# Another order of the step loop, and gate biases written into PSUM by ScalarE from the third pair on

## The chip, the cores and the metric

The kernel runs on one core of a Trainium2 chip. The metric is the device time of one execution in microseconds, as the median of several runs. Beside it there is one execution under the hardware profiler, which gives a span (first to last instruction) and the rows shown below. The engines are TensorE (PE; its weight loads are PEld), VectorE (DVE), ScalarE (ACT), GpSimd (POOL) and SyncE (SP), each with a queue of its own that is worked through in order. They wait for each other by semaphores.

## The reference

The input x has 64 sequences of 32 steps with 128 features; cond has 64 rows of 128. Four layers are added to x one after the other: an attention over the 32 steps, an LSTM (L1), a plain recurrence with tanh (L2) and a second LSTM (L3). The state h of all three starts from cond.

```python
# L1 and L3 (LSTM), per step t
a = x[:, t] @ Wx + b + prev_h @ Wh          # 4 gates of 128
i, f, o = sigmoid(a[:, :H]), sigmoid(a[:, H:2*H]), sigmoid(a[:, 2*H:3*H])
g = tanh(a[:, 3*H:])
c = f * c + i * g
h = o * tanh(c)
# L2
h = tanh(h @ Wh + x[:, t] @ Wx + b)
# the whole
x = x + attention(cond, x)
x = x + L1(x, cond);  x = x + L2(x, cond);  x = x + L3(x, cond)
```

## The kernel before

Features lie on the 128 partitions, and the 64 sequences are the columns: a gate of one step is a tile of 128x64. The attention comes first, in four chunks, and ends with `x_run`, the running x of shape (128, 32 steps, 64). Then the three recurrences run as a staircase. Step t of L2 needs x after L1, and step t of L3 needs x after L2, so L2 runs about two steps and L3 three steps behind L1. The loop goes over pairs of steps (`k`; `a` is the even step, `b` the odd one). A program of fixed order is written out for each engine; nothing schedules at run time but the semaphores.

One LSTM step makes this round:

- TensorE adds three parts into a PSUM bank that holds the four gates of a pair (L1: banks 0 and 1 in turn, L3: banks 2 and 3; L2: banks 4 and 5). They are the bias (`bias_half`, L741, two products of 96x256 bf16 per pair, which open the bank with start=True), the product of x with Wx (`gates_from_x`, L747, f32, both steps of the pair at once; the profile counts two matmuls for each) and the recurrent product. The latter is split into f16 parts: `high_product` (L756, eight products with `hhi`) and `low_product` (L762, four products with `hlo`, the rest of h). The last low product releases ScalarE.
- ScalarE: sigmoid of i and f (L322, 128x128), tanh of g (L324), sigmoid of o (L329), and later tanh of c (`tanh_c`, L336).
- VectorE: `cell_terms` (ig_fc, L572), `cell` (c, L576), `hidden` (hhi, L581, and h, L584), `hidden_low` (hlo, L597).

c and g lie in PSUM bank 7 for L1 and bank 6 for L3. L2 has one product of x (`rnn_x`, L791), two high and one low product, two tanh on ScalarE (h2 by L342, h2hi by L345), and on VectorE `rnn_split` (h2lo, L588) and `sum2` (x after L2, L592). POOL adds the h of a pair to x_run for L1 (L223) and for L3 (L228); `rnn_x` waits for the former. SP stores each finished pair.

`keep_clock` (L806) issues matmuls of 128x512 on zeros that no one reads. The loop has four of them in its first pair and 5, 4 and 8 in the last one (`FIRST_TURN`, `LAST_TURNS`). In the first pair VectorE also makes the low parts of the weights of L3 and L2 (L471) and adds the residual of the later steps (`residual`, L436).

## Time and profile before

| | |
|---|---|
| median of 3 runs | 122.95 us (122.83 to 123.44) |
| the profiled execution | 122.79 us, span 120.9 us |
| busy, share of the span | PE 92%, PEld 75%, DVE 75%, ACT 59%, POOL 20% |
| chain that ended last | DVE 50%, PE 20%, ACT 18%, issue 6%, DMA 4% |
| loop of the recurrences | from about 29 us to the last sum at 118.3 us |

A time "start, length" of a row is in microseconds from the start of the span. Operations of one engine overlap in their pipeline, so what counts for a queue is the distance from one start to the next, which is shorter than the length. A matmul of 128x64 lasts 0.19 us but the next one starts 0.03 us later.

### The profile page before, as it was taken

What the parts mean: (1) busy time and instruction counts of PE and PEld (TensorE: products, weight loads), DVE (VectorE), ACT (ScalarE), POOL (GpSimd) and SP (SyncE); (2) the same over time, 40 slices, a digit from 0 to 9 for tenths busy, and PEclk for the clock granted to TensorE, in tenths of its full rate; (3) what the DMA queues carried; (4) which work ended last, traced back from release to release, by engine and by line L of the source; (5) the groups of instructions that cost most, each with busy time, mean ns of one, the idle gap of its engine ahead of it and who ended that gap; (6) DMA issues with size and microseconds to landing.
All of it is one profiled execution on the core that took longest, in us unless ns stands there. A gap on an engine that the chain in (4) does not pass through costs nothing.

```text
span 120.9 us, 3946 instructions
## 1 busy us (share of the span) xinstructions
PE 111.6 (92%) x1485; PEld 90.2 (75%) x1485; DVE 90.6 (75%) x452; ACT 70.8 (59%) x347; POOL 24.3 (20%) x53
## 2 busy tenths in 40 slices
PE   6699999998969999999999999999999999989960
PEld 2244468886959888898988989889898988967620
DVE  0027799993897898889889798898888888896451
ACT  4048659752265675756766576675856766564330
POOL 7843700000101113031120311113031120311110
PEclk9999999999999999999999999999999999999998
DMA  2992600000000000010000000010010010000000
GB/s 66 268 368 74 197 9 8 0 0 0 0 0 5 3 22 27 0 30 0 22 26 2 24 5 22 0 30 22 0 27 0 22 30 0 27 0 24 9 12 22
DMA packets 3934, 4.24 MB, mean 35 GB/s; under 512 B 620, under 2 KB 3020, under 8 KB 3916
## 3 DMA queue, kind: packets, MB, share of 16 engines
q1 hardware_dynamic: 3772, 3.87, 10.4%
q8 instruction: 11, 0.18, 0.7%
q10 hardware_dynamic: 144, 0.13, 0.3%
q14 instruction: 7, 0.06, 0.2%
HBM read 2.90 MB, written 1.05 MB: 33 GB/s over the span
## 4 chain that ended last, share of the span: by engine, by line
DVE 50%; PE 20%; ACT 18%; issue 6%; DMA 4%
DVE ig_fc L572 13%; ACT bank L336 10%; DVE hlo L597 9%; DVE bank L576 8%; DVE hhi L581 5%; PE bank L747 5%; PE bank L664 5%; ACT bank L324 4%; ACT gates L322 4%; DMA wqk<-wqk_in 4%; PE bank L806 4%; DVE probT L431 4%; DVE h L584 3%; DVE x_run L436 3%; PE bank L756 2%
## 5 line engine op out<-in xcount | busy, mean ns | idle before, releaser
L747 PE MATMUL bank<-x_run,WXs 128*128 128x128 f32 x256 | 45.5, 296 | 1.1 <-DVE x_run L436 0.6
L747 PEld LDWEIGHTS bank<-x_run,WXs 128*128 128x128 f32 x256 | 34.6, 192 | 3.3 <-DVE x_run L592 1.1
L336 ACT ACTIVATE bank<-bank 128x64 f32<-128x64 f32 x64 | 13.3, 208 | 23.7 <-DVE bank L576 23.1
L322 ACT ACTIVATE gates<-bank 128x128 f32<-128x128 f32 x64 | 17.7, 276 | 11.4 <-PE bank L762 8.3
L572 DVE TENSOR_TENSOR ig_fc<-gates,bank 128x128 f32<-128x128 f32 x64 | 18.4, 288 | 6.4 <-ACT bank L324 5.0
L756 PE MATMUL bank<-hhi,WHhi 128*128 128x64 f16 x248 | 22.8, 193 | 0.1
L756 PE MATMUL bank<-hhi,WHlo 128*128 128x64 f16 x248 | 22.7, 193 | 0.0
L581 DVE TENSOR_TENSOR hhi<-gates,bank 128x64 f16<-128x64 f32 x62 | 13.8, 222 | 9.2 <-ACT bank L336 4.7
L756 PEld LDWEIGHTS bank<-hhi,WHhi 128*128 128x128 f16 x248 | 19.0, 98 | 1.8 <-DVE hhi L581 1.3
L762 PE MATMUL bank<-hlo,WHhi 128*128 128x64 f16 x248 | 17.7, 194 | 1.1 <-DVE hlo L597 0.2
L756 PEld LDWEIGHTS bank<-hhi,WHlo 128*128 128x128 f16 x248 | 16.9, 98 | 0.5
L228 POOL TENSOR_TENSOR x_run<-x_run,h 128x128 f32<-128x128 f32 x15 | 6.8, 456 | 49.6 <-DVE h L584 49.6
L762 PEld LDWEIGHTS bank<-hlo,WHhi 128*128 128x128 f16 x248 | 13.1, 98 | 4.5 <-DVE hlo L597 2.9
L597 DVE TENSOR_TENSOR hlo<-h,hhi 128x64 f16<-128x64 f32 x62 | 15.7, 254 | 0.7
L741 PE MATMUL bank<-gate_cols,gate_bias 96*128 96x256 bf16 x64 | 15.1, 274 | 0.0
L576 DVE TENSOR_TENSOR bank<-ig_fc 128x64 f32<-128x64 f32 x64 | 14.6, 228 | 0.8
L223 POOL TENSOR_TENSOR x_run<-x_run,h 128x128 f32<-128x128 f32 x16 | 7.9, 491 | 35.1 <-DVE h L584 35.1
L324 ACT ACTIVATE bank<-bank 128x64 f32<-128x64 f32 x64 | 14.2, 223 | 0.0
L584 DVE TENSOR_TENSOR h<-gates,bank 128x64 f32<-128x64 f32 x64 | 13.7, 214 | 0.5 <-ACT bank L336 0.5
L329 ACT ACTIVATE gates<-bank 128x64 f32<-128x64 f32 x64 | 13.7, 215 | 0.0
L806 PE MATMUL bank<-warm 128*128 128x512 bf16 x30 | 8.7, 433 | 1.0 <-DVE warm L382 1.0
L664 PE MATMUL bank<-xT,wqk 128*128 128x512 f32 x16 | 7.9, 614 | 0.9 <-DMA wqk<-wqk_in 0.9
(106 smaller groups left out, 163.6 us busy)
## 6 DMA issues: line engine op xcount, KB each, us to landing
xT<-xT_in SPq DMA_DIRECT2D x4, 256.0 KB, 6.0
out<-x_run SPq DMA_DIRECT2D x16, 64.0 KB, 1.6
WH<-wh_in SPq DMA_DIRECT2D x1, 576.0 KB, 6.4
WX<-wx_in SPq DMA_DIRECT2D x1, 576.0 KB, 5.1
wv<-wv_in SPq DMA_DIRECT2D x1, 256.0 KB, 4.5
gb_in<-gate_bias_in SPq DMA_DIRECT2D x1, 144.0 KB, 6.8
small<-small_in SPq DMA_DIRECT2D x1, 130.5 KB, 4.3
wqk<-wqk_in ACTq DMA_DIRECT2D x1, 128.0 KB, 4.5
```

The lines of the kernel that those rows point to most:

```text
L322: nc.scalar.activation(L.gates[:, 0:2, :], pair_cols(bk, 0, 2, s), ACT.Sigmoid, scale=unscale).then_inc(L.if_r, 1)
L324: nc.scalar.activation(L.g.unsqueeze(1), pair_cols(bk, 3, 4, s), ACT.Tanh, scale=unscale).then_inc(L.g_r, 1)
L336: nc.scalar.activation(L.tc, L.c, ACT.Tanh).then_inc(L.tc_r, 1)
L572: nc.vector.tensor_tensor(L.igfc[:, :, :], L.gates[:, 0:2, :], L.g_and_c, ALU.mult).then_inc(L.igfc_r, 1)
L576: nc.vector.tensor_tensor(L.c, L.igfc[:, 0, :], L.igfc[:, 1, :], ALU.add).then_inc(L.c_r, 1)
L581: nc.vector.tensor_tensor(L.hhi[:, :], L.gates[:, 2, :], L.tc, ALU.mult).then_inc(L.hhi_r, 1)
L584: nc.vector.tensor_tensor(L.h[:, t % 4, :], L.gates[:, 2, :], L.tc, ALU.mult).then_inc(L.h_r, 1)
L597: nc.vector.tensor_tensor(L.hlo[:, :], L.h[:, t % 4, :], L.hhi[:, :], ALU.subtract).then_inc(L.hlo_r, 1)
L741: mm(bank[L.banks[p % 2]][:, 2 * half * PB:(2 * half + 2) * PB], gate_bias[:, L.bias, :], gate_cols[:, g, :].rearrange("r g n -> r (g n)") ...
L747: last = mm(bank[L.banks[p % 2]][:, g * PB:(g + 1) * PB], WXs[:, L.w0 + g, :], x_of(p), start=False, stop=False, skip_group_check=True)
L756: mm(ps(g), part[:, w + g, :], hhi[:, :], start=False, stop=False, skip_group_check=True)
L762: last = mm(ps(g), WHhi[:, w + g, :], hlo[:, :], start=False, stop=True, skip_group_check=True)
```

## The change

Two things change.

The order of all three loops is new. Every helper now returns at once where its step is out of range, and one body is written for all pairs. On VectorE `hidden` is split into `hidden_high` (hhi) and `hidden` (h), and the operations of L1 and L3 alternate. L3's x products stand in one block behind L1's odd step. POOL's sums keep their order.

From the third pair on (p >= 2) the gate biases of L1 and L3 are no longer products of TensorE. ScalarE writes them into the bank by `bias`, two ACTIVATEs (Copy) of 128x256 per pair and layer, from nine scaled columns (`bias_scaled`) that VectorE makes once (`scaled_bias_columns`) from nine more columns of the small input. The x products then add to what stands in the bank, and `x_products` waits for `bias_r`. Pairs 0 and 1 keep the products. L2 keeps its bias product (`rnn_bias`). The last three groups of `keep_clock` become one of six, between the last two steps of L3, and the four of the first pair go.

```diff
-    FIRST_TURN, LAST_TURNS = 4, (5, 4, 8)
+    LAST_TURN = 6
...
+            def bias(L, p, half):
+
+                if not 2 <= p < NP:
+                    return
+                if p == 2 and half == 0:
+                    act.wait_ge(bias_ready, 1)
+                if half == 0:
+                    act.wait_ge(L.if_r, 2 * p - 2)
+                else:
+                    act.wait_ge(L.o_r, 2 * p - 2)
+                g0 = L.w0 + 2 * half
+                nc.scalar.activation(bank[L.banks[p % 2]][:, 2 * half * PB:(2 * half + 2) * PB].rearrange("p (g n) -> p g n", g=2),
+                                     bias_scaled[:, g0:g0 + 2].unsqueeze(2).to_broadcast([D, 2, PB]),
+                                     ACT.Copy).then_inc(L.bias_r, 1)
...
+            for k in range(-2, NP + 2):
+                a = 2 * k
+                tanh_c(L1, a)
+                bias(L3, k - 1, 1)
+                rnn(a - 1)
+                i_f(L3, a - 3)
+                g(L3, a - 3)
+                o(L3, a - 3)
+                rnn_high(a - 1)
+                i_f(L1, a + 1)
+                g(L1, a + 1)
+                o(L1, a + 1)
+                tanh_c(L3, a - 3)
+                bias(L3, k, 0)
+                bias(L1, k + 2, 0)
+                tanh_c(L1, a + 1)
+                bias(L1, k + 2, 1)
+                i_f(L3, a - 2)
+                g(L3, a - 2)
+                o(L3, a - 2)
+                i_f(L1, a + 2)
+                g(L1, a + 2)
+                tanh_c(L3, a - 2)
+                rnn(a)
+                rnn_high(a)
+                o(L1, a + 2)
...
+            def scaled_bias_columns():
+                dve.wait_ge(ld_small, 16)
+                nc.vector.tensor_scalar(bias_scaled[:, :], bias_columns, upf[:, 0:1].bitcast(f32), None,
+                                        ALU.mult).then_inc(bias_ready, 1)
...
+            for k in range(0, NP + 3):
+                a = 2 * k
+                hidden_low(L3, a - 5)
+                hidden_high(L1, a - 1)
+                hidden(L1, a - 1)
+                hidden_low(L1, a - 1)
+                if k == 1:
+                    residual(2, slice(EARLY, S), x1_ready)
+                cell_terms(L3, a - 4)
+                cell(L3, a - 4)
+                cell_terms(L1, a)
+                hidden_high(L3, a - 4)
+                cell(L1, a)
+                hidden(L3, a - 4)
+                rnn_split(a - 2)
+                hidden_low(L3, a - 4)
+                hidden_high(L1, a)
+                hidden(L1, a)
+                hidden_low(L1, a)
                 if k == 0:
                     weights_low(1)
                 if k == 1:
                     residual(3, slice(EARLY, S), x1_ready)
...
+                sum2(a - 1)
+                sum2(a - 2)
+                cell_terms(L3, a - 3)
+                cell(L3, a - 3)
+                rnn_split(a - 1)
+                cell_terms(L1, a + 1)
+                hidden_high(L3, a - 3)
+                cell(L1, a + 1)
+                hidden(L3, a - 3)
...
+            for k in range(-1, NP + 3):
+                a = 2 * k
...
+                rnn_high(a - 3)
+                next_rnn_bias(k - 1)
+                rnn_low(a - 3)
+                lstm_low(L3, a - 5)
+                lstm_high(L1, a - 1)
+                lstm_low(L1, a - 1)
+                x_products(L1, k, (1,))
+                if k - 2 == 1:
+                    second_bias(L3)
+                x_products(L3, k - 2, (0, 2, 1, 3,))
+                lstm_high(L3, a - 4)
+                lstm_low(L3, a - 4)
+                if a - 4 == S - 2:
+                    keep_clock(LAST_TURN, END_BANK)
...
+                lstm_high(L1, a)
+                lstm_low(L1, a)
+                rnn_high(a - 2)
+                rnn_x(k - 1)
+                rnn_low(a - 2)
+                if k + 1 == 1:
+                    second_bias(L1)
+                x_products(L1, k + 1, (0, 2, 3,))
+                lstm_high(L3, a - 3)
```

What stands in a row on each engine, in the steady part of the loop:

VectorE before, from L1's odd step into L3's: the cell of a layer, its hhi, h and hlo, then the other layer. Names end in the layer's number, bank 7 is c of L1, bank 6 c of L3.

```order
L572 TENSOR_TENSOR ig_fc1<-gates1,bank7 128x128
L597 TENSOR_TENSOR hlo3<-h3,hhi3 128x64
L576 TENSOR_TENSOR bank7<-ig_fc1 128x64
L581 TENSOR_TENSOR hhi1<-gates1,bank7 128x64
L584 TENSOR_TENSOR h1<-gates1,bank7 128x64
L597 TENSOR_TENSOR hlo1<-h1,hhi1 128x64
L572 TENSOR_TENSOR ig_fc3<-gates3,bank6 128x128
L576 TENSOR_TENSOR bank6<-ig_fc3 128x64
L588 TENSOR_TENSOR h2lo<-h2,h2hi 128x64
L581 TENSOR_TENSOR hhi3<-gates3,bank6 128x64
L584 TENSOR_TENSOR h3<-gates3,bank6 128x64
```

VectorE now, around an even step of both:

```order
L609 TENSOR_TENSOR ig_fc3<-gates3,bank6 128x128
L615 TENSOR_TENSOR bank6<-ig_fc3 128x64
L609 TENSOR_TENSOR ig_fc1<-gates1,bank7 128x128
L621 TENSOR_TENSOR hhi3<-gates3,bank6 128x64
L615 TENSOR_TENSOR bank7<-ig_fc1 128x64
L629 TENSOR_TENSOR h3<-gates3,bank6 128x64
L635 TENSOR_TENSOR h2lo<-h2,h2hi 128x64
L648 TENSOR_TENSOR hlo3<-h3,hhi3 128x64
L621 TENSOR_TENSOR hhi1<-gates1,bank7 128x64
L629 TENSOR_TENSOR h1<-gates1,bank7 128x64
L648 TENSOR_TENSOR hlo1<-h1,hhi1 128x64
```

Between hhi and hlo of L3 there stand now c of L1, h of L3 and h2lo, and hhi of L3 stands between ig_fc and c of L1.

ScalarE before, with tanh of c as the row from bank 7 to bank 7 (L1) or bank 6 to bank 6 (L3):

```order
L336 ACTIVATE bank7<-bank7 128x64
L322 ACTIVATE gates3<-bank2 128x128
L324 ACTIVATE bank6<-bank2 128x64
L329 ACTIVATE gates3<-bank2 128x64
L336 ACTIVATE bank6<-bank6 128x64
L322 ACTIVATE gates1<-bank0 128x128
L324 ACTIVATE bank7<-bank0 128x64
L342 ACTIVATE h2<-bank5 128x64
L329 ACTIVATE gates1<-bank0 128x64
L345 ACTIVATE h2hi<-bank5 128x64
L336 ACTIVATE bank7<-bank7 128x64
```

ScalarE now, from a tanh of c of L3; L355 is the bias write:

```order
L366 ACTIVATE bank6<-bank6 128x64
L355 ACTIVATE bank2<-bias_scaled 128x256
L355 ACTIVATE bank0<-bias_scaled 128x256
L366 ACTIVATE bank7<-bank7 128x64
L355 ACTIVATE bank0<-bias_scaled 128x256
L325 ACTIVATE gates3<-bank3 128x128
L334 ACTIVATE bank6<-bank3 128x64
L341 ACTIVATE gates3<-bank3 128x64
L325 ACTIVATE gates1<-bank1 128x128
L334 ACTIVATE bank7<-bank1 128x64
L366 ACTIVATE bank6<-bank6 128x64
L374 ACTIVATE h2<-bank4 128x64
```

Three bias writes stand around L1's tanh of c (the fourth, L3's second half, comes after L1's next tanh of c), and L3's gates and L1's gates follow each other with no tanh of c between them.

TensorE before, from the last high product of L1's odd step to L3's first; L741 is a bias product of 128x256:

```order
L756 MATMUL bank1<-hhi1,WHlo 128x64
L741 MATMUL bank0<-gate_cols,gate_bias 128x256
L762 MATMUL bank1<-hlo1,WHhi 128x64 x4
L747 MATMUL bank0<-x_run,WXs 128x128
L791 MATMUL bank4<-x_run,WXs 128x128
L756 MATMUL bank4<-h2hi,WHhi 128x64
L756 MATMUL bank4<-h2hi,WHlo 128x64
L762 MATMUL bank4<-h2lo,WHhi 128x64
L741 MATMUL bank0<-gate_cols,gate_bias 128x256
L741 MATMUL bank2<-gate_cols,gate_bias 128x256
L756 MATMUL bank3<-hhi3,WHhi 128x64
```

TensorE now, after L1's even step, and then after L1's odd step:

```order
L799 MATMUL bank0<-hlo1,WHhi 128x64 x4
L793 MATMUL bank5<-h2hi,WHhi 128x64
L793 MATMUL bank5<-h2hi,WHlo 128x64
L838 MATMUL bank5<-x_run,WXs 128x128
L799 MATMUL bank5<-h2lo,WHhi 128x64
L784 MATMUL bank1<-x_run,WXs 128x128 x3
L793 MATMUL bank2<-hhi3,WHhi 128x64
```

```order
L799 MATMUL bank0<-hlo1,WHhi 128x64 x4
L784 MATMUL bank1<-x_run,WXs 128x128
L784 MATMUL bank3<-x_run,WXs 128x128 x4
L793 MATMUL bank3<-hhi3,WHhi 128x64
L793 MATMUL bank3<-hhi3,WHlo 128x64
```

The rows of L741 are gone. L1's other three x products and L3's high products follow `rnn_x` (L838) directly, and L3's four x products stand in one block ahead of its high products.

## Rows read from the trace of the kernel before

**Rows 1.** Page: busy time of each engine; granted clock in 40 slices.

```profile
PE 111.6 (92%) x1485; PEld 90.2 (75%) x1485; DVE 90.6 (75%) x452; ACT 70.8 (59%) x347; POOL 24.3 (20%) x53
...
PEclk9999999999999999999999999999999999999998
```

**Rows 2.** In order of time, L1 step 0: start, length, engine, line, operation.

```profile
29.12 0.29 DVE L572 TENSOR_TENSOR ig_fc<-gates,bank 128x128 f32<-128x128 f32 x1 [1.74 <-ACT bank L324]
...
29.45 0.23 DVE L576 TENSOR_TENSOR bank<-ig_fc 128x64 f32<-128x64 f32 x1
...
29.71 0.21 ACT L336 ACTIVATE bank<-bank 128x64 f32<-128x64 f32 x1 [0.48 <-DVE bank L576]
...
29.95 0.22 DVE L581 TENSOR_TENSOR hhi<-gates,bank 128x64 f16<-128x64 f32 x1 [0.27 <-ACT bank L336]
...
30.09 0.21 DVE L584 TENSOR_TENSOR h<-gates,bank 128x64 f32<-128x64 f32 x1
...
30.34 0.22 DVE L597 TENSOR_TENSOR hlo<-h,hhi 128x64 f16<-128x64 f32 x1
...
30.62 0.29 PE L762 MATMUL bank<-hlo,WHhi 128*128 128x64 f16 x4
...
30.95 0.28 ACT L322 ACTIVATE gates<-bank 128x128 f32<-128x128 f32 x1 [1.03 <-PE bank L762]
...
31.12 0.22 ACT L324 ACTIVATE bank<-bank 128x64 f32<-128x64 f32 x1
...
31.27 0.22 ACT L329 ACTIVATE gates<-bank 128x64 f32<-128x64 f32 x1
...
31.37 0.29 DVE L572 TENSOR_TENSOR ig_fc<-gates,bank 128x128 f32<-128x128 f32 x1
```

**Rows 3.** In order of time, VectorE, steady part and its ends.

```profile
38.72 0.29 DVE L572 TENSOR_TENSOR ig_fc<-gates,bank 128x128 f32<-128x128 f32 x1
...
72.17 0.29 DVE L572 TENSOR_TENSOR ig_fc<-gates,bank 128x128 f32<-128x128 f32 x1
...
72.38 0.36 DVE L597 TENSOR_TENSOR hlo<-h,hhi 128x64 f16<-128x64 f32 x1
...
72.67 0.22 DVE L576 TENSOR_TENSOR bank<-ig_fc 128x64 f32<-128x64 f32 x1
...
105.87 0.29 DVE L572 TENSOR_TENSOR ig_fc<-gates,bank 128x128 f32<-128x128 f32 x1
```

**Rows 4.** In order of time, ScalarE, tanh of c, then gates.

```profile
74.33 0.21 ACT L336 ACTIVATE bank<-bank 128x64 f32<-128x64 f32 x1 [0.48 <-DVE bank L576]
74.45 0.27 ACT L322 ACTIVATE gates<-bank 128x128 f32<-128x128 f32 x1
```

**Rows 5.** In order of time, POOL, a sum of L3.

```profile
72.21 0.45 POOL L228 TENSOR_TENSOR x_run<-x_run,h 128x128 f32<-128x128 f32 x1 [3.29 <-DVE h L584]
```

**Rows 6.** In order of time, TensorE: two bias products, high product.

```profile
69.61 0.39 PE L741 MATMUL bank<-gate_cols,gate_bias 96*128 96x256 bf16 x2
69.83 0.19 PE L756 MATMUL bank<-hhi,WHhi 128*128 128x64 f16 x1
```

**Rows 7.** In order of time, ScalarE: a copy of 512 columns.

```profile
17.53 0.60 ACT L266 ACTIVATE v_tok<-bank 128x512 f32<-128x512 f32 x1 [1.11 <-PE bank L681]
```

**Rows 8.** In order of time, the tail: VectorE, POOL and TensorE.

```profile
109.33 0.22 DVE L584 TENSOR_TENSOR h<-gates,bank 128x64 f32<-128x64 f32 x1 [0.27 <-ACT bank L336]
...
109.63 0.46 POOL L223 TENSOR_TENSOR x_run<-x_run,h 128x128 f32<-128x128 f32 x1 [0.80 <-DVE h L584]
...
112.90 0.94 PE L747 MATMUL bank<-x_run,WXs 128*128 128x128 f32 x6
...
113.67 0.19 PE L756 MATMUL bank<-hhi,WHhi 128*128 128x64 f16 x1
...
113.90 0.47 PE L747 MATMUL bank<-x_run,WXs 128*128 128x128 f32 x2
...
118.28 0.23 DVE L647 TENSOR_TENSOR x_run<-x_run,h 128x64 f32<-128x64 f32 x1
```

More of the change, by code:

```diff
@@ L60, in attention_then_stacked_recurrences @@
         v_tok = sb("v_tok", [P, NG, D])
-        small = sb("small", [P, 2 * B + 5 + D])
+        small = sb("small", [P, 2 * B + 5 + D + NW])
         condT = small[:, 0:B]
@@ L65, in attention_then_stacked_recurrences @@
         bv_row = small[0:1, 2 * B + 5:2 * B + 5 + D]
+        bias_columns = small[:, 2 * B + 5 + D:2 * B + 5 + D + NW]
         wqk = sb("wqk", [D, 2, D])
@@ L229, in sum3 @@
                                         ALU.add).then_inc(L3.sum_r, 1)
-            for k in range(NP + 2):
-                if 2 <= k <= NP:
+            for k in range(NP + 1):
+                if 0 <= k - 2 < NP - 1:
                     sum3(k - 2)
@@ L334, in tanh_c @@
             def tanh_c(L, t):
+                if not 0 <= t < S:
+                    return
                 act.wait_ge(L.c_r, t + 1)
@@ L338, in rnn @@
             def rnn(t):
+                if not 0 <= t < S:
+                    return
                 act.wait_ge(pre2, t + 1)
@@ L568, in cell_terms @@
             def cell_terms(L, t):
+                if not 0 <= t < S:
+                    return
                 dve.wait_ge(L.g_r, t + 1)
@@ L586, in rnn_split @@
             def rnn_split(t):
+                if not 0 <= t < S - 1:
+                    return
                 dve.wait_ge(h2hi_r, t + 1)
@@ L590, in sum2 @@
             def sum2(t):
+                if not 0 <= t < S:
+                    return
                 dve.wait_ge(h2_r, t + 1)
@@ L797, in rnn_high, with second_bias, next_rnn_bias, x_products @@
             def rnn_high(t):
+                if not 0 < t < S:
+                    return
+                if t == 1:
+                    pe.wait_ge(wlo_ready, len(W_PARTS))
                 high_product(rnn_columns(t), W2, h2hi, h2hi_r, t, (0,))
             def rnn_low(t):
+                if not 0 < t < S:
+                    return
                 low_product(rnn_columns(t), W2, h2lo, h2lo_r, t, (0,)).then_inc(pre2, 1)
+            def second_bias(L):
+                if L is L3:
+                    pe.wait_ge(x1_ready, NC)
+                bias_half(L, 1, 0)
+                bias_half(L, 1, 1)
+            def next_rnn_bias(p):
+                if 0 < p < NP:
+                    if p == 1:
+                        pe.wait_ge(x1_ready, NC - 1)
+                    rnn_bias(p)
+            def x_products(L, p, gates):
+                if 2 <= p < NP:
+                    pe.wait_ge(L.bias_r, 2 * p - 2)
+                if L is L1 and 0 < p < NP:
+                    gates_from_x(L, p, gates)
+                if L is L3 and 0 <= p < NP:
+                    pe.wait_ge(sum2_r, 2 * p + 2)
+                    last = gates_from_x(L, p, gates)
+                    if p == 0 and gates[-1] == LAST_X3:
+                        last.then_inc(L.pre, 1)
             def keep_clock(n, spare):
```

194 lines of the change are left out of this document (47 added, 147 removed).

## The prediction

> **What bounds the kernel now.** I read the page's busy shares first, then the stretch from 29 to 120 us in order of time. TensorE is busy for 92% of the span and VectorE for 75% [rows 1], but a busy TensorE only says that its pipeline is never empty. So I looked for a step of the recurrence with nothing beside it. There is one at the start, step 0 of L1 [rows 2]: ig_fc at 29.12, c at 29.45, tanh of c at 29.71, hhi 29.95, h 30.09, hlo 30.34, low products 30.62, sigmoid of i and f 30.95, tanh of g 31.12, next ig_fc 31.37. From start to start that is 0.33 + 0.26 + 0.24 + 0.14 + 0.25 + 0.28 + 0.33 + 0.17 + 0.25 = 2.25 us. I call it the bare step. Two of them, 4.50 us, are the least that a pair can take, since L1, L2 and L3 each need the step before.
>
> The loop takes more: L1's ig_fc of step 4 stands at 38.72 and that of step 30 at 105.87 [rows 3], so 13 pairs took 67.15, 5.165 each. The 0.665 over the bare 4.50 is what the three layers cost each other in the in-order queues. One piece is seen directly: hlo of L3 at 72.38 lasts 0.36 instead of 0.22, while POOL's sum runs from 72.21 to 72.66 [rows 2, 3, 5], and L1's c waits behind it. The bound is therefore the order of the work on VectorE, ScalarE and TensorE together. No engine's total is the bound: a change of order can reach the 0.665 and no more.
>
> **Spacing of the queues.** The order only matters through how soon the next instruction of an engine starts. VectorE: 0.21 after an ig_fc [rows 3], 0.14 after a 64-column operation, as from hhi to h [rows 2], 0.25 where the next reads its result. ScalarE: 0.17 after i and f, 0.15 after g [rows 2], 0.12 after a tanh of c [rows 4]. TensorE: two bias products 0.22 [rows 6]; three f32 products of x 0.77, the eight high products 0.23 [rows 8].
>
> **The new order, steady part.** I walked one pair with these spacings, with 0 at L1's ig_fc of its even step. L3 is the longer chain. Between its hhi and its hlo VectorE now has L1's c, L3's h and L2's h2lo: 4 x 0.14 = 0.56 where the bare step has 0.39, so +0.17. In the other half there are c of L1 and h: 0.14 + 0.14 + 0.25 = 0.53, +0.14. I find nothing else in front of L3: its gates come ahead of L1's on ScalarE, and its tanh of c finds the engine free (wanted at 2.45; the o of L1 ahead of it ends its slot at 2.44). So the pair takes 4.50 + 0.31 = **4.81 us**. L1 has to fit in the same 4.81. It is late by 0.09 at c (behind hhi of L3), 0.06 at hhi (behind hlo of L3), about 0.04 at its ig_fc, 0.05 at the second c and 0.04 at the second tanh of c: 0.28, inside the 0.31. Before, VectorE served the cells one after another; now each layer's operations stand in the other's waits, and that is the gain.
>
> **The biases.** Removed from TensorE: four products of 256 columns a pair, 4 x 0.11 = 0.44. They are not on the chain by themselves, but the new order needs the room. The five x products in one row (5 x 0.26 = 1.28, from about 1.77) and L3's high products (0.23) end at 3.3, and L3's low products are wanted at 3.5. Added on ScalarE: four ACTIVATEs of 128x256 a pair. The trace has none. From below: 128 columns last 0.28 and are followed after 0.17 [rows 2]; 512 columns last 0.60 [rows 7], so a column costs 0.32 / 384 = 0.00083, and 256 columns last 0.39 and hold the queue for 0.17 + 0.11 = 0.28. From above: 0.39, no overlap with the next at all. A gain in itself is excluded, as it is added work on a queue that the chains use. I take 0.28, because it follows the slope of the same operation. Two of the four stand between L3's and L1's tanh of c: 0.12 + 0.56 = 0.68 after the former, where L1 wants 0.64. That is the 0.04 above. Up to 0.32 each costs nothing, since L1 has slack; at 0.39 each the pair takes 2 x 0.07 = 0.14 more, 1.8 us in all. The other two stand in gaps of ScalarE (0.80 to 1.08 with its next work at 1.33; 3.25 to 3.53 with L3's gates at 3.82). VectorE's scaling of nine bias columns stands in the chain of the start: one more small operation, at the 0.14 spacing less something, 0.10.
>
> **L2 and POOL.** rnn_x waits for POOL's sum of L1. It starts 0.30 after h and lasts 0.46 [rows 8], so rnn_x can go 0.8 after h. Behind it TensorE has three x products, L3's high products and L2's three small ones, about 1.4 together, and L3's low products must start 2.4 after that h. Slack 0.1 to 0.2: no cost, but little cover. On ScalarE L2's two tanh and the o of L1 stand behind the same wait, with 0.16 to spare.
>
> **The ends.** Start: four bare steps from 29.12 would put ig_fc of step 4 at 38.12; before it is at 38.72. The new order waits in step 2 (both late residual sums and L2's first operations stand ahead of the next ig_fc, 0.2) and for the bias columns (0.1): 38.4, gain 0.3, bounds 38.1 to 38.9. The last two L1 steps, to h of step 31, take 3.46 before (105.87 to 109.33) and 2.46 + 1.05 = 3.51 now: -0.05. Tail, from that h to the last sum: 118.28 - 109.33 = 8.95 before. Now the x products of the last pair can start after 0.80 (POOL) + L2's two steps, at 2.99 instead of 3.57 (112.90): L2's first step no longer waits behind five warming products. The rest takes 5.53 where it took 5.38, as L3's step 29 ends later than the x products: 0.43 gained.
>
> **Sum.** 13 x (5.165 - 4.81) = 4.62; + 0.30 - 0.05 + 0.43 = 5.30. The profiled execution took 122.79 (span 120.9, 1.89 outside it), so 117.5. It lies 0.16 below the median of 122.95, less than I can resolve. **Forecast 117.5 us**, its own range 116.0 to 118.8 (a pair of 4.70 to 4.91). Chance 0.62.
>
> **Rivals.**
> (a) VectorE's neighbour and dearer ScalarE writes, 0.17. The 0.36 of hlo against 0.22 [rows 2, 3] shows what a sum on POOL does to an operation that starts inside it. In my walk both hlo that follow h by 0.25 start 0.05 ahead of POOL (which starts 0.30 after h), and L1's second hlo starts 0.04 after POOL's sum of L3 has ended. If one or two fall inside, or a bias write holds the queue for 0.39, a pair takes 4.95 to 5.09: 119.3 to 121.1. The Trainium skill, "SBUF — State Buffer", section "Who interferes with whom", says that a VectorE instruction with two inputs in SBUF contends with a GpSimd instruction that reads SBUF, and that issue order decides who waits. By that rule hlo and h2lo are at risk and hhi, h and c, with an operand in PSUM, are not; the 0.36 agrees, and so does hhi's even 0.22.
> (b) The clock, 0.08. 17 of the warming products in the last pairs become 6, and the four at the first turn go. All slices but the last read 9, full speed [rows 1], with those products in place. If the clock falls to 1.2 GHz in the thinner tail (TensorE has some 0.8 us of work in 2.4 before the last x products), the x products cost 1.0 more and the high and low products 0.5: 119.0. With the start as well, 120.5. The Trainium skill, "TensorE: Matmul & The Clock Gate", section "What's actually happening", says that the throttled state is the default and activity releases it, which speaks for this rival; the trace of before cannot refute it.
> (c) Slower than before, 0.06. The loop closes through POOL: h of L1, sum, rnn_x, and behind it on TensorE L3's products and on ScalarE o and tanh of c of L1. It decides once rnn_x comes more than about 0.15 late; each 0.1 beyond that costs 1.3 us, and from 0.5 late the kernel is slower than now. At 0.6 late: 4.81 + 0.45 = 5.26 a pair, 123.4. Against it: POOL has one sum of 0.46 at a time and no queue in front of it.
> (d) No change, 0.02: L3's chain meets a wait of 0.35 that I have missed, 122.
> (e) Better than the forecast's range, 0.05: my spacings, some twenty to a pair and each read to 0.01 or 0.02, add up too long, and a pair takes 4.65: 115.4.
>
> **The numbers.** Range 116.0 to 120.3: it leaves out (e), (c), (d) and the upper end of (a) and (b), some 0.18. By over 0.5% (0.6 us, about what a measurement of this kernel can tell from no change): faster 0.91 (forecast, (e), (a), nearly all of (b)), same 0.03, slower 0.06.
>
> **What would show it.** In the new trace: ig_fc of L1 at equal steps 4.81 apart for two; c of L1 between hhi and h of L3; ACTIVATEs of 256 columns with the next start 0.28 later; hlo at 0.22 everywhere; TensorE at about 85% by its spacing and a clock of 9 to the end; rnn_x not the last thing that L3's low products wait for. A pair above 4.95, or tanh of c of L1 waiting behind a bias write by more than 0.1, would make the forecast wrong.

## The result, and the profile after

The two kernels were timed in turn on one chip: before 122.89 us (median of 4 runs, 122.59 to 123.44), after **118.27 us** (median of 4, 117.83 to 120.58). The ratio is 0.961, with a 95% interval of 0.956 to 0.965. Run again in rounds with the first three experiments, the changed kernel took 118.35 (6 runs, 117.54 to 121.47) against 123.06, ratio 0.961 [0.958, 0.965].

The first profiled execution of the changed kernel took 120.58. It begins step 0 of L1 at 32.16 instead of 29.13, with slower projection products at the start (733 ns instead of 613 in the mean of 16). From there to the last sum it takes 83.77, and 83.71 in the execution shown below. Some executions of every kernel are some 3 us longer, in three profiles by such a late start; the medians include them, the ratios do not, and profiles are compared from L1's step 0 on.

The rows from here to the experiments are of an execution of the changed kernel that took 117.54. The page: engines, granted clock in 40 slices.

```profile
PE 103.9 (90%) x1414; PEld 84.4 (73%) x1414; DVE 89.6 (78%) x453; ACT 85.1 (74%) x403; POOL 24.9 (22%) x53
...
PEclk9999999999999999999999999999999999999996
```

Against [rows 1] ScalarE went from 59% to 74%, TensorE from 92% to 90%, and the clock reads 9 up to the last slice (6 where it was 8). The gain has to be looked for in the distances between the steps. VectorE in order of time (start, length, engine, line, operation) over one pair, from L3's even ig_fc to the next one:

```profile
66.50 0.29 DVE L609 TENSOR_TENSOR ig_fc<-gates,bank 128x128 f32<-128x128 f32 x1 [0.23 <-ACT bank L334]
66.83 0.23 DVE L615 TENSOR_TENSOR bank<-ig_fc 128x64 f32<-128x64 f32 x1
67.08 0.29 DVE L609 TENSOR_TENSOR ig_fc<-gates,bank 128x128 f32<-128x128 f32 x1
67.33 0.22 DVE L621 TENSOR_TENSOR hhi<-gates,bank 128x64 f16<-128x64 f32 x1
67.47 0.23 DVE L615 TENSOR_TENSOR bank<-ig_fc 128x64 f32<-128x64 f32 x1
67.61 0.21 DVE L629 TENSOR_TENSOR h<-gates,bank 128x64 f32<-128x64 f32 x1
67.74 0.22 DVE L635 TENSOR_TENSOR h2lo<-h,h2hi 128x64 f16<-128x64 f32 x1
67.88 0.22 DVE L648 TENSOR_TENSOR hlo<-h,hhi 128x64 f16<-128x64 f32 x1
...
68.90 0.29 DVE L609 TENSOR_TENSOR ig_fc<-gates,bank 128x128 f32<-128x128 f32 x1
...
69.73 0.22 DVE L621 TENSOR_TENSOR hhi<-gates,bank 128x64 f16<-128x64 f32 x1
...
70.25 0.23 DVE L648 TENSOR_TENSOR hlo<-h,hhi 128x64 f16<-128x64 f32 x1
...
71.29 0.29 DVE L609 TENSOR_TENSOR ig_fc<-gates,bank 128x128 f32<-128x128 f32 x1 [0.24 <-ACT bank L334]
```

Rows 66.50, 66.83, 67.33, 67.61 and 67.88 are L3's ig_fc, c, hhi, h and hlo, rows 67.08 and 67.47 are L1's ig_fc and c, 67.74 is L2's h2lo. 71.29 - 66.50 = 4.79: this is the new pair, where [rows 3] gave 5.165. L3's chain, piece by piece, from this view of both kernels (before: ig_fc of L3 at 68.57, 70.94 and 73.74):

| piece of L3's chain, even and odd step | bare [rows 2] | before | after |
|---|---|---|---|
| ig_fc to c | 0.33 + 0.33 | 0.33 + 0.34 | 0.33 + 0.32 |
| c to hhi (ScalarE between) | 0.50 + 0.50 | 0.50 + 0.50 | 0.50 + 0.51 |
| hhi to hlo | 0.39 + 0.39 | 0.51 + 0.60 | 0.55 + 0.52 |
| hlo to the next ig_fc (TensorE, ScalarE) | 1.03 + 1.03 | 1.03 + 1.36 | 1.02 + 1.04 |
| pair | 4.50 | 5.17 | 4.79 |

Most of what was gained is the wait behind hlo. Its 1.36 in the kernel before can be read on TensorE, here L3's x products (L747) before and behind its high products (not shown), and then its low products (L762):

```profile
71.69 0.49 PE L747 MATMUL bank<-x_run,WXs 128*128 128x128 f32 x2
...
72.69 0.47 PE L747 MATMUL bank<-x_run,WXs 128*128 128x128 f32 x2
73.00 0.28 PE L762 MATMUL bank<-hlo,WHhi 128*128 128x64 f16 x4
```

hlo began at 72.38 and lasted 0.36 [rows 3], 0.14 more than elsewhere, but it was over at 72.74. The low products stood behind the x product: they started 0.62 after hlo instead of 0.28. So in L3's own chain the order on TensorE was the longer wait, and the longer hlo was hidden under it; what it delayed was c of L1, which stands behind it on VectorE. In the new order the x products stand in a block ahead of the high products, and no hlo falls inside a sum of POOL. What is left over the bare step stands between hhi and hlo. The distances of the pairs on L1's ig_fc are 4.78 to 4.82 in ten of the 13 pairs; the first is 4.74, and two are 4.93 and 4.95. From step 4 (38.28) to step 30 (100.75) the 13 pairs take 62.47, 4.805 each.

Next come three views of the changed kernel: ScalarE from tanh of c of L3 to tanh of c of L1; TensorE (the block of x products, L3's first high product, its low products); POOL (sum of L3, sum of L1):

```profile
69.49 0.21 ACT L366 ACTIVATE bank<-bank 128x64 f32<-128x64 f32 x1
69.61 0.68 ACT L355 ACTIVATE bank<-bias_scaled 128x256 f32<-128x256 f32 x2
70.22 0.19 ACT L366 ACTIVATE bank<-bank 128x64 f32<-128x64 f32 x1
```

```profile
68.80 1.42 PE L784 MATMUL bank<-x_run,WXs 128*128 128x128 f32 x10
70.06 0.19 PE L793 MATMUL bank<-hhi,WHhi 128*128 128x64 f16 x1
...
70.54 0.29 PE L799 MATMUL bank<-hlo,WHhi 128*128 128x64 f16 x4
```

```profile
70.30 0.49 POOL L232 TENSOR_TENSOR x_run<-x_run,h 128x128 f32<-128x128 f32 x1 [3.71 <-DVE h L629]
70.87 0.49 POOL L227 TENSOR_TENSOR x_run<-x_run,h 128x128 f32<-128x128 f32 x1
```

The two bias writes hold ScalarE from 69.61 to 70.22, 0.305 each. TensorE starts L3's low products (70.54) 0.29 after hlo (70.25), with its block of x products long over (the high products before it begin at 70.06). POOL's sum of L1 starts 0.08 after its sum of L3 has ended. No hlo is lengthened: all 62 last 0.22 to 0.23, while before one per pair lasted 0.36 [rows 3].

### The profile page after: what moved, and what is told of

Read it like the earlier page. It is cut to its first block, busy times and chain, and to the rows that moved or that the text cites. A ratio compares the mean times of both kernels' runs of the same rounds, so it can differ in the third digit from the quotient of the medians.

```text
span 118.6 us, 3931 instructions
## 1 busy us (share of the span) xinstructions
PE 106.4 (90%) x1414; PEld 85.1 (72%) x1414; DVE 90.0 (76%) x453; ACT 85.1 (72%) x403; POOL 24.8 (21%) x53
## 4 chain that ended last, share of the span: by engine, by line
DVE 60%; PE 21%; ACT 7%; issue 5%; DMA 4%
DVE ig_fc L609 12%; DVE bank L615 11%; DVE hlo L648 6%; PE bank L799 5%; PE bank L784 5%; PE bank L701 5%; DVE h L629 5%; DVE hhi L621 5%; DMA wqk<-wqk_in 4%; ACT gates L325 4%; DVE x_run L641 4%; DVE probT L460 4%; DVE h2lo L635 3%; DVE x_run L465 3%; PE bank L793 3%
## 5 line engine op out<-in xcount | busy, mean ns | idle before, releaser
L784 PE MATMUL bank<-x_run,WXs 128*128 128x128 f32 x256 | 37.4, 287 | 1.5 <-DVE x_run L641 0.9
L784 PEld LDWEIGHTS bank<-x_run,WXs 128*128 128x128 f32 x256 | 31.9, 191 | 2.3 <-issue 1.6
L355 ACT ACTIVATE bank<-bias_scaled 128x256 f32<-128x256 f32 x56 | 20.5, 382 | 0.0
L793 PEld LDWEIGHTS bank<-hhi,WHhi 128*128 128x128 f16 x248 | 17.1, 98 | 3.8 <-DVE hhi L621 3.4
L232 POOL TENSOR_TENSOR x_run<-x_run,h 128x128 f32<-128x128 f32 x15 | 7.4, 494 | 56.1 <-DVE h L629 56.1
L799 PEld LDWEIGHTS bank<-hlo,WHhi 128*128 128x128 f16 x248 | 10.7, 97 | 6.8 <-DVE hlo L648 3.2
L648 DVE TENSOR_TENSOR hlo<-h,hhi 128x64 f16<-128x64 f32 x62 | 13.8, 223 | 1.6
L341 ACT ACTIVATE gates<-bank 128x64 f32<-128x64 f32 x64 | 14.3, 223 | 0.0
L227 POOL TENSOR_TENSOR x_run<-x_run,h 128x128 f32<-128x128 f32 x16 | 7.8, 490 | 26.7 <-DVE h L629 25.7
L701 PE MATMUL bank<-xT,wqk 128*128 128x512 f32 x16 | 9.7, 733 | 0.6 <-DMA wqk<-wqk_in 0.6
L374 ACT ACTIVATE h<-bank 128x64 f32<-128x64 f32 x32 | 7.1, 222 | 2.3 <-PE bank L799 1.2
```

Source lines behind the costliest of these rows:

```text
L341: nc.scalar.activation(L.gates[:, 2:3, :], pair_cols(bk, 2, 3, s), ACT.Sigmoid, scale=unscale).then_inc(L.o_r, 1)
L355: nc.scalar.activation(bank[L.banks[p % 2]][:, 2 * half * PB:(2 * half + 2) * PB].rearrange("p (g n) -> p g n", g=2), bias_scaled[:, g0:g0 ...
L648: nc.vector.tensor_tensor(L.hlo[:, :], L.h[:, t % 4, :], L.hhi[:, :], ALU.subtract).then_inc(L.hlo_r, 1)
L701: mm(bank[qk_bank(c, which)][:, :], wqk[:, which, :], xT[:, cols], start=True, stop=True).then_inc(done, 1)
L784: last = mm(bank[L.banks[p % 2]][:, g * PB:(g + 1) * PB], WXs[:, L.w0 + g, :], x_of(p), start=False, stop=False, skip_group_check=True)
L793: mm(ps(g), part[:, w + g, :], hhi[:, :], start=False, stop=False, skip_group_check=True)
```

## The experiments

All are edits of the changed kernel unless said otherwise. "Pair" is the usual distance of L1's ig_fc from one even step to the next in the profiled execution; a whole pair counts 13 times.

**1. The changed kernel again.**

> The changed kernel without an edit, for a second profile of it. In the first profile the first ig_fc of L1 stood at 32.16, 3.0 later than before, while from there on a pair took 4.79. My theory: the loop is the change, and the 3.0 belong to that execution's start (its first projection products took 3.75 for four where before they took 1.96), so here ig_fc of step 0 stands at 29.2 to 29.4, a pair takes 4.79, the last sum stands at about 112.9, and the median is 117.8 to 118.3. Rival: the changed kernel starts later by its nature (nine more columns loaded, one more operation); then ig_fc of step 0 stands at 30 or later again.

118.35 us, as told above; step 0 at 29.13, last sum at 112.84. The rival is out: nothing in the changed kernel makes it start late.

**2. The new order alone.** All four bias products per pair go back to TensorE: L3's two ahead of its x products, L1's two behind the low products of its even step. ScalarE writes none, and VectorE's scaling of the bias columns goes. The warming products stay as in the changed kernel, six in the last pair, so they count as part of the order here.

```diff
-                bias(L3, k - 1, 1)
...
-                bias(L3, k, 0)
-                bias(L1, k + 2, 0)
...
-                bias(L1, k + 2, 1)
...
-                if 2 <= p < NP:
-                    pe.wait_ge(L.bias_r, 2 * p - 2)
+                if L is L3 and 2 <= p < NP:
+                    bias_half(L, p, 0)
+                    bias_half(L, p, 1)
...
+                if 2 <= k + 1 < NP:
+                    bias_half(L1, k + 1, 0)
+                    bias_half(L1, k + 1, 1)
```

> The new order, but the gate biases of all pairs stay products of TensorE: those of L3 right ahead of its x products, those of L1 right behind the low products of its even step. My theory (the order is the gain, by VectorE's and ScalarE's queues): the bias products of L3 fall into TensorE's slack of about 0.25 a pair, and those of L1 (0.22) into an idle stretch of 0.14 ahead of rnn_x, so a pair takes 4.83 to 4.90 instead of 4.79, and the kernel 118.3 to 119.4. Rival (relief of TensorE is the gain): a pair goes back to 5.1 or more, 122.

117.92 us (6 runs, 117.19 to 120.79), ratio to before 0.957 [0.953, 0.961]. TensorE: L3's bias products, its first high product, its low products:

```profile
69.25 0.38 PE L773 MATMUL bank<-gate_cols,gate_bias 96*128 96x256 bf16 x2
...
70.36 0.19 PE L788 MATMUL bank<-hhi,WHhi 128*128 128x64 f16 x1
...
70.68 0.29 PE L794 MATMUL bank<-hlo,WHhi 128*128 128x64 f16 x4
```

The pair is 4.78, as with the biases on ScalarE. I had expected 4.83 to 4.90, so this missed on the good side. The two bias products (69.25) lengthen the block, and L3's high products start at 70.36, but hlo is not there before 70.40, so the low products still start 0.28 after it. TensorE had the room all along. So the order is the whole gain, and moving the biases gives nothing on top. Nor did the scaling of the bias columns cost anything visible: L1's first four steps take 9.15 here as well, and step 0 stands at 29.33, no earlier than with it.

**3. The biases alone.** The kernel before with `bias` on ScalarE (L3's first half and L1's first half ahead of a tanh of c each, the other two ahead of L3's tanh of c) and without the products from the third pair on; its order is otherwise the old one.

> The old order, with the gate biases from the third pair on written by ScalarE, in its idle stretches ahead of three of the four tanh of c. My theory: of the four bias products only one stood on the chain, the 0.11 ahead of the low products of L1's odd step; a pair takes 5.03 to 5.15 instead of 5.165, and the kernel 121.0 to 122.8. Rival (relief of TensorE is the gain): a pair takes 4.8, 118.

122.95 us (12 runs), ratio 1.000 [0.998, 1.002]; pair 5.164, no change at all, where I had expected a small gain. Odd step of L1 in this kernel: hlo, TensorE's low products, ScalarE's tanh of c of L3, i and f of L1:

```profile
73.74 0.23 DVE L629 TENSOR_TENSOR hlo<-h,hhi 128x64 f16<-128x64 f32 x1
...
74.12 0.28 PE L794 MATMUL bank<-hlo,WHhi 128*128 128x64 f16 x4
...
74.53 0.20 ACT L356 ACTIVATE bank<-bank 128x64 f32<-128x64 f32 x1
74.64 0.28 ACT L325 ACTIVATE gates<-bank 128x128 f32<-128x128 f32 x1
```

The low products come 0.38 after hlo instead of 0.50, as I expected, since a bias product no longer stands ahead of them. But i and f start at 74.64, 0.52 later, where it was 0.40 before (low products at 74.05, i and f at 74.45): they wait behind tanh of c of L3 on ScalarE, as in [rows 4]. The time of that bias product had been hidden under this other wait.

**4. No warming products in the last pair.** `LAST_TURN` from 6 to 0.

> The changed kernel without its last six warming products. My theory: the loop and the last x products run at full clock without them, and only the twelve recurrent products of the last step could be slower: 0 to 0.4 us more than the changed kernel. Rival (the clock is at stake in the tail): 0.5 us more or above, with the granted clock below 1.0 before the last products.

118.28 us, ratio 0.962 [0.957, 0.967], not to be told from the changed kernel. The tail (ig_fc of L1's step 31 to the last sum) is 9.77 instead of 9.62. The products do hold the clock: without them TensorE was busy for 0.08 of the window from 109.2 to 110.2, the granted clock then read 0.66 and in the next two windows of 1 us 0.50, and L3's last low products took 0.40 instead of 0.29. With them it read 1.00 up to the last product. So they are worth about 0.15.

**5. Every bias write twice.**

```diff
+        spare = sb("spare", [P, 56, 2 * PB])
+        turn = [0]
...
+                nc.scalar.activation(spare[:, turn[0], :].rearrange("p (g n) -> p g n", g=2),
+                                     bias_scaled[:, g0:g0 + 2].unsqueeze(2).to_broadcast([D, 2, PB]),
+                                     ACT.Copy)
+                turn[0] += 1
```

> The changed kernel with every bias write of ScalarE followed by a second, useless one of the same 256 columns into a spare tile in SBUF; the output is unchanged. It prices ScalarE's queue by itself. Theory A (the two writes between L3's and L1's second tanh of c all but fill the room: in the changed kernel the tanh starts 0.09 after its input): four writes at about 0.31 stand there, so 0.61 more, minus nothing to spare: 0.45 to 0.6 per pair of steps, some 13 pairs, so 124 to 126. Theory B (ScalarE's writes are hidden and what little they cost lies elsewhere, since taking them all away gave only 0.03 per pair): under 0.2 per pair, below 121.

127.62 us, ratio to before 1.040 [1.036, 1.044]; pair 5.54. Theory A's cause, but dearer than I had it (0.45 to 0.6 a pair). ScalarE, the first of the four writes behind tanh of c of L3 and the tanh of c of L1, and VectorE's hhi of L1:

```profile
68.56 0.41 ACT L357 ACTIVATE spare<-bias_scaled 128x256 f32<-128x256 f32 x1
...
69.78 0.18 ACT L372 ACTIVATE bank<-bank 128x64 f32<-128x64 f32 x1
...
69.99 0.22 DVE L627 TENSOR_TENSOR hhi<-gates,bank 128x64 f16<-128x64 f32 x1 [0.57 <-ACT bank L372]
```

Four writes hold the queue for 1.22, which is 0.61 more than the two of the changed kernel, and VectorE stands idle for 0.57. The other 0.15 of the 0.76 I did not trace to a place; the two writes elsewhere in the pair are doubled too, and I had taken those as free. So the writes of the change fit, but with next to nothing to spare: the first four cost 0.00 per pair, the next four 0.76.

**6. One bias write moved from before to behind L1's tanh of c.**

```diff
                 bias(L3, k, 0)
-                bias(L1, k + 2, 0)
                 tanh_c(L1, a + 1)
+                bias(L1, k + 2, 0)
```

> The changed kernel with one of the two bias writes between L3's and L1's second tanh of c moved behind L1's, so that this tanh no longer waits 0.09 for ScalarE's queue. It tells where the 0.03 per pair went that biases on ScalarE cost against the order alone (4.811 against 4.783). Theory A (it is this wait): 4.78 per pair, 117.9 to 118.2. Rival B (it is elsewhere, or the two writes that now stand ahead of L3's gates make L3 late): 4.81 to 4.90, 118.3 to 119.5.

118.22 us, ratio 0.962 [0.957, 0.966], pair 4.78. Rival B as to the cause: L1's tanh of c no longer waits, and nothing is gained, as L1 is not the longer chain. The mean of 4.811 (pairs from step 6 on) against 4.783 in experiment 2, of which I asked where it is, lies in two single pairs: in both profiles of the changed kernel and in that of experiment 4 they are 4.93 or 4.94 (steps 10 to 12 of L1) and 4.95 (28 to 30), here 4.88 and 5.00, and with all biases on TensorE there is none. That is 0.3 us in all. In the first of them both h2lo on VectorE (0.27 behind h instead of 0.13) and i and f of L3 on ScalarE (0.22 behind L2's tanh instead of 0.15) start late with nothing shown that they wait for. I can't say why; this stays open.

**7. h and hlo of L3 ahead of c of L1 and h2lo.** In both halves:

```diff
                 hidden_high(L3, a - 4)
-                cell(L1, a)
                 hidden(L3, a - 4)
-                rnn_split(a - 2)
+                cell(L1, a)
                 hidden_low(L3, a - 4)
+                rnn_split(a - 2)
```

> The changed kernel with VectorE's order inside both halves changed back in one respect: h of L3 and its low part stand ahead of c of L1 and of the split of the plain recurrence. It tests the term of 0.17 plus 0.14 that the prediction charged to L3's chain for three operations in its way. Theory A (L1's chain is as long as L3's by now, so what L3's gains L1's loses: its c comes 0.14 later in each half): 4.84 to 4.90 per pair against 4.80, 118.7 to 119.5. Rival B (L3's chain alone sets the pair, as the prediction's sum has it, so that taking its 0.24 away from each pair is a gain): 4.55 per pair, about 115.

118.52 us, ratio 0.965 [0.962, 0.969]; pair 4.83, span 116.2 against 115.5. Theory A in kind, just under its range: hlo of L3 now comes 0.40 after hhi, but the gain does not arrive. VectorE in an even half (ig_fc, hhi and hlo of L3, and its next ig_fc):

```profile
66.41 0.29 DVE L609 TENSOR_TENSOR ig_fc<-gates,bank 128x128 f32<-128x128 f32 x1
...
67.37 0.21 DVE L621 TENSOR_TENSOR hhi<-gates,bank 128x64 f16<-128x64 f32 x1
...
67.77 0.21 DVE L648 TENSOR_TENSOR hlo<-h,hhi 128x64 f16<-128x64 f32 x1
...
68.96 0.29 DVE L609 TENSOR_TENSOR ig_fc<-gates,bank 128x128 f32<-128x128 f32 x1
```

hhi waits behind L1's ig_fc, which comes late by now (66.41 to 67.37 is 0.96 instead of 0.83), and from hlo to the next ig_fc there is 1.19 instead of 1.02, for the reason of the next experiment. In the odd half, where no h2lo is in play, hlo's gain arrives. L1 is now the longer chain: its c stands 0.46 and 0.51 behind its ig_fc instead of 0.39 and 0.37, each time behind h of L3.

**8. The new order alone, with h2lo behind hlo of L3** (experiment 2 with the last two lines of the edit just shown, and no other). I hoped that it would be faster than both.

> The new order with all bias products on TensorE, and with the even step's low part of L3 ahead of the split of the plain recurrence, so that L3's chain loses 0.14 of its 0.31 and nothing else is put later than L2's split. It looks for a version that beats the changed kernel. Theory A (L1's chain, with some 0.28 of waits of its own, takes over at once): 4.76 to 4.79 per pair against 4.783 with the order alone, 117.6 to 118.0. Rival B (L3's chain alone sets the pair): 4.65, about 116.2. Rival C (the split is wanted as soon, since the plain recurrence is near the chain): 4.85, about 118.8.

119.70 us, ratio 0.974 [0.970, 0.977]; pair 4.93. Rival C, and worse than its 4.85. VectorE's hhi, hlo and h2lo and TensorE's low products of L2 and L3, first in experiment 2, then here:

```profile
67.48 0.22 DVE L616 TENSOR_TENSOR hhi<-gates,bank 128x64 f16<-128x64 f32 x1
...
67.89 0.22 DVE L630 TENSOR_TENSOR h2lo<-h,h2hi 128x64 f16<-128x64 f32 x1
68.02 0.22 DVE L643 TENSOR_TENSOR hlo<-h,hhi 128x64 f16<-128x64 f32 x1
...
69.05 0.29 DVE L604 TENSOR_TENSOR ig_fc<-gates,bank 128x128 f32<-128x128 f32 x1
...
68.26 0.19 PE L794 MATMUL bank<-h2lo,WHhi 128*128 128x64 f16 x1
68.30 0.29 PE L794 MATMUL bank<-hlo,WHhi 128*128 128x64 f16 x4
```

```profile
68.19 0.22 DVE L616 TENSOR_TENSOR hhi<-gates,bank 128x64 f16<-128x64 f32 x1
...
68.72 0.23 DVE L643 TENSOR_TENSOR hlo<-h,hhi 128x64 f16<-128x64 f32 x1
68.86 0.22 DVE L630 TENSOR_TENSOR h2lo<-h,h2hi 128x64 f16<-128x64 f32 x1
...
69.92 0.29 DVE L604 TENSOR_TENSOR ig_fc<-gates,bank 128x128 f32<-128x128 f32 x1
...
69.13 0.20 PE L794 MATMUL bank<-h2lo,WHhi 128*128 128x64 f16 x1
69.17 0.28 PE L794 MATMUL bank<-hlo,WHhi 128*128 128x64 f16 x4
```

hlo came 0.54 after hhi, and comes 0.53 after it now: it has to be 0.25 behind h in any case, and h2lo had stood in that gap for nothing. But TensorE has L2's low product ahead of L3's, so L3's low products are 0.45 behind their hlo instead of 0.28, and hhi to the next ig_fc is 1.73 instead of 1.57.

**9. One more small operation ahead of hlo of L3.** A sum of 128x64 of VectorE, once per pair.

```diff
+                    nc.vector.tensor_tensor(spare[:, :], xT[:, 0:B], xT[:, 0:B], ALU.add)
```

> The changed kernel with one useless sum of 128 x 64 on VectorE ahead of the even step's low part of L3, once per pair (14 pairs). It measures what one more operation costs at the very place where the change put the split of the plain recurrence. Theory A (the place is on the chain): its start-to-start distance of 0.14 in full, 4.94 per pair, 119.9 to 120.4. Rival B (L3's low part is not what the chain waits for there, since L1's bounds the pair): 0 to 0.05 per pair, under 119.

120.31 us, ratio 0.977 [0.972, 0.982]; pair 4.91. Theory A: 0.13 in full. The place between h2lo and hlo is on the chain.

**10. The same operation in VectorE's gap of 0.24 ahead of L3's ig_fc.**

> The changed kernel with the same useless sum of 128 x 64 on VectorE, once per pair in 14 pairs, but behind the low part of L1 where VectorE idles 0.24 before L3's ig_fc. It is the control of the run with the sum in front of L3's low part (4.935 per pair, 120.31). Theory A (only the place counts): 4.80 to 4.83 per pair, 118.2 to 118.6. Rival B (one more instruction costs its time anywhere, or VectorE's total sets the pair): 4.93, 120.

120.61 us, ratio 0.969 [0.964, 0.975]; from L1's step 0 on its profile takes 84.50 against 83.71, and the pair is 4.85. Neither theory: it costs 0.065. VectorE's added sum and the next ig_fc, and POOL beside them:

```profile
69.69 0.48 DVE L653 TENSOR_TENSOR spare<-xT 128x64 f32<-128x64 f32 x1
70.10 0.27 DVE L610 TENSOR_TENSOR ig_fc<-gates,bank 128x128 f32<-128x128 f32 x1
...
69.60 0.49 POOL L228 TENSOR_TENSOR x_run<-x_run,h 128x128 f32<-128x128 f32 x1
```

Here the sum lasts 0.48 (0.46 in the mean of 14) instead of 0.22 in experiment 9, and ig_fc starts 0.41 after it. It falls inside POOL's sum of L1. That is the price that [rows 3] and [rows 5] showed for hlo, twice as high here. The ends fit one reading: the sum of VectorE ends 0.08 after that of POOL (70.17 against 70.09), and so did hlo before (72.74 against 72.66). It is the same for all 14 such hlo of the kernel before and all 13 added sums that start inside one of POOL. So it is held until POOL is done, and how much longer it lasts depends on how early in POOL's sum it starts.

**11. POOL later.** A memset of 128x128 ahead of each sum of L1.

```diff
+                nc.gpsimd.memset(spare[:, :], 0.0)
                 nc.gpsimd.tensor_tensor(x_run[:, 2 * p:2 * p + 2, :], x_run[:, 2 * p:2 * p + 2, :], pair(L1.h, p),
```

> The changed kernel with one useless memset of 128 x 128 on GpSimd ahead of each running sum of L1, so that the sum and the products of the plain recurrence behind it come about 0.2 later. It measures the slack of GpSimd's path. Theory A (slack of 0.04, from the changed kernel's trace, where L3's low products start with both their inputs there at 71.17 and 71.21): about 0.16 per pair, 120.0 to 120.8. Rival B (slack of 0.1 to 0.2, as the prediction had it): 0 to 0.1 per pair, 118.2 to 119.5.

119.09 us, ratio 0.970 [0.967, 0.974]; pair 4.85. Both numbers lie in the range of rival B, but the reason is theory A's. h of L1, POOL, and TensorE's x product of L2 (L838 of the changed kernel, L840 here):

```profile
66.23 0.21 DVE L631 TENSOR_TENSOR h<-gates,bank 128x64 f32<-128x64 f32 x1
...
66.67 0.46 POOL L229 TENSOR_TENSOR x_run<-x_run,h 128x128 f32<-128x128 f32 x1
...
67.17 0.49 PE L840 MATMUL bank<-x_run,WXs 128*128 128x128 f32 x2
```

The sum starts 0.44 after h instead of 0.29, but lasts 0.46 instead of 0.49, and L2's x product follows it sooner: 0.94 after h, where it was 0.84 in the changed kernel (66.64 after the h at 65.80). So only 0.10 of the delay arrived on TensorE, and the pair grew by 0.065. The slack there is 0.035, as theory A read it from the trace; what theory A had wrong is how late the memset makes the product. Differences of 0.01 are at the limit of these readings, so the slack is known to be small, not to the hundredth.

**12. VectorE's cells one after another.** hhi, h and hlo of L3 ahead of ig_fc of L1 in both halves; the other engines keep the new order.

```diff
                 cell(L3, a - 4)
-                cell_terms(L1, a)
                 hidden_high(L3, a - 4)
-                cell(L1, a)
                 hidden(L3, a - 4)
-                rnn_split(a - 2)
                 hidden_low(L3, a - 4)
+                cell_terms(L1, a)
+                cell(L1, a)
+                rnn_split(a - 2)
```

> The changed kernel with VectorE's cells one after another: ig_fc, c, hhi, h and hlo of L3, and only then those of L1, in both halves; the orders of the other engines stay the new ones. It tests the prediction's statement that the gain comes from each layer's operations standing in the other's waits. Theory A (it does): VectorE's queue holds 1.36 from one ig_fc to the next cell's instead of 0.58, so two cells and the sums take 2.7 to 2.95 a half, 5.4 to 5.9 per pair, 126 to 132. Rival B (the gain lies in the orders of TensorE and ScalarE, and VectorE's matters little): 4.8 to 5.1 per pair, under 122.

134.43 us, ratio 1.091 [1.087, 1.096]; pair 5.90. Theory A for the pair, at its upper end; the time lies above its 126 to 132. The gain needs the interleaving on VectorE: with cells in turn the new orders of ScalarE and TensorE are far worse than the kernel before. The reverse, VectorE's new order beside the old orders of ScalarE and TensorE, was not run, and the wait of 0.34 behind the x product on TensorE is the largest single piece of the gain. How the gain divides between the three orders stays open.

## Why the prediction was right or wrong

The forecast was 117.5 with a range of 116.0 to 120.3; the time is 118.3. Sign and range held, and the sum is close term by term. But one step of it was wrong, and five terms were mis-sized: a bias write, POOL's slack, the start, L1's last two steps and the tail.

| term, from L1's step 0 (29.12) on | predicted gain | measured |
|---|---|---|
| start, to ig_fc of step 4 | 0.30 | 9.60 - 9.15 = 0.45 |
| 13 pairs | 4.62 (4.81 each) | 67.15 - 62.47 = 4.68 (4.805) |
| last two steps of L1, to its last h | -0.05 | 3.46 - 3.36 = 0.10 |
| tail, to the last sum | 0.43 | 8.95 - 8.73 = 0.22 |
| sum | 5.30 | 5.45 |

The table compares the profiled executions. That of the changed kernel, 117.54, is its fastest; by the medians the gain is 4.62 and 4.71 in the two sets of runs. So that the profile took almost exactly the forecast 117.5 is partly luck: the start and L1's last steps gave 0.15 more each, the tail 0.21 less, and the other executions take up to 1 us more.

**The bound** (two bare steps of 4.50, and 0.665 of mutual waits) held: the new pair of 4.79 lies between, L3's chain is the longer one, though by little (in experiment 7 L1's took over at 4.83), and experiments 9 and 12 show that an edit of VectorE's order alone moves the pair by 0.13 and by 1.12.

**L3's chain** was predicted at +0.17 and +0.14 and is +0.16 and +0.13. The size is right, but its account "between its hhi and its hlo VectorE now has L1's c, L3's h and L2's h2lo: 4 x 0.14" is only half right. hlo also has to stand 0.25 behind h, so c of L1 costs 0.14 and h2lo next to nothing: experiment 8 took h2lo out of there and hlo came 0.01 sooner. And "nothing else in front of L3" left out that L2's low product stands ahead of L3's on TensorE. With h2lo where it is this costs 0.00; 0.26 later (0.67 behind hhi instead of 0.41) it costs 0.15.

**"The new order needs the room"**, said of TensorE's 0.44, was wrong, and this is the step that failed. The same walk said that the x block and the high products end at 3.3 and the low products are wanted at 3.5, which leaves 0.2. Two bias products of 0.11 just fill that (in experiment 2 L3's low products still start 0.28 behind hlo), and the other two stand where TensorE waits for POOL (L2's x product comes 0.94 behind h with them instead of 0.84, and L1's h stands 0.76 instead of 0.70 ahead of L3's ig_fc, which makes up for most of it). I had the numbers and did not set them against each other. Experiment 2 showed 4.78 without any help from ScalarE.

**The biases' price.** 0.28 predicted for each, 0.305 measured (taken from 69.61 to 70.22), within its bounds. L1's second tanh of c starts 0.09 late instead of 0.04. "Up to 0.32 each costs nothing" held as far as 0.305: experiments 2 and 6 remove these waits and the pair stays 4.78. Twice as much costs 0.76, where the prediction's way of reckoning gives some 0.55.

**L2 and POOL.** Slack "0.1 to 0.2" was too high: it is 0.035 (experiment 11). Some 0.04 of that is that L2's x product goes 0.84 after h, not 0.80. "No queue in front of it" is only just true: POOL's sum of L3 ends 0.08 ahead of the sum of L1.

**The ends.** The start gained 0.15 more than forecast; 0.10 of that was the price put on the scaling of the bias columns, which experiment 2 does not show. L1's last two steps gained 0.15 more. The tail gained 0.21 less: the x products of the last pair come 3.30 after h (104.11 to 107.41) instead of 2.99.

**The rivals.** (a) did not come: hlo has its 0.22 everywhere. Experiment 10 showed that its mechanism is real and hits what starts inside a sum of POOL. In experiments 7, 9 and 10 one hlo each starts 0.04 to 0.07 inside such a sum and lasts 0.47 to 0.50. The Trainium skill says, under "SBUF — State Buffer", "Who interferes with whom", that a VectorE instruction with both inputs in SBUF contends with GpSimd reading SBUF. The trace agrees: 0.48 inside against 0.22 outside, and an ig_fc with one input in PSUM keeps its 0.29 beside a sum of POOL (the row of 72.17 in [rows 3], with the sum from 72.21 in [rows 5]). (c), (d) and (e) did not come either. (b), the clock in the tail, did come in some of the edited kernels. Three windows of 1 us of experiment 6. The columns are the busy share of PE, PEld, DVE, ACT and POOL, then the granted clock, the share of the DMA engines and GB/s:

```profile
105.90:106.90 1.00, 0.63 (x15) 0.55 (x15) 0.62 (x4) 0.69 (x5) 0.00 (x0) 1.00 0.04 4
106.90:107.90 1.00, 0.40 (x4) 0.37 (x3) 0.81 (x4) 0.63 (x4) 0.00 (x0) 0.92 0.00 0
107.90:108.90 1.00, 1.00 (x7) 1.00 (x6) 0.65 (x4) 0.21 (x1) 0.22 (x1) 0.50 0.00 0
```

PEclk falls from 1.00 to 0.50, that is from 2.4 to 1.2 GHz, at about 107.8, after windows in which TensorE was busy for 0.63 and 0.40. The tail is 10.51 instead of 9.62. The profile of experiment 9 shows the same (10.61), after windows with 0.69 and 0.40; those of experiments 5 and 12 fall to 0.50 in the tail as well. In the profile of the changed kernel TensorE was busy for 0.69 and 0.40 in the same places, and the clock stayed at 1.00. So the same tail goes either way, and TensorE's busy time in these windows doesn't show what separates the two. The predicted price was 1.5, the measured one 0.9 to 1.0. It does not explain why the median of the changed kernel lies 0.8 above the forecast: the mean granted clock over the whole execution was 0.976 to 0.987 in the four profiled executions with the fall, while the runs of 118.02, 118.34 and 118.36 have 0.992, 1.000 and 0.999. Only the run of 118.54 has a clock like those, 0.976. What the others lose stays open, as they have no profile.

## What to carry to other kernels

Where several dependent chains share in-order queues, find the length of a bare step first and then walk one period of the new order by hand with start-to-start distances from the trace: here some twenty distances, nearly all of 0.1 to 0.3, gave the pair to 0.02. Then set the times of the walk against each other before calling a resource short: the 0.2 that made the bias products harmless stood in the walk. Relief on an engine is worth only what its next wait allows: TensorE lost 0.44 of work per pair and nothing came of it, in the old order as in the new. A small operation is free in the 0.25 in which a dependent one has to wait anyway, and to move it out of there can cost more than it gives, if another queue has its reader ahead of the chain's.
